# Other sides of the buffers in W2, another address of the leftover block, another order in the first microseconds

### Which function is being tuned?

```python
def _gc(x, adj, W, b):
    return adj @ (x @ W) + b
h = relu(_gc(x, adj, W1, b1))          # inside: x is jnp.maximum(_layernorm(x), 0.0)
h = relu(_gc(h, adj, W2, b2))
return _gc(h, adj, W3, b3)
# x (2708, 512), W1 (512, 1024), W2 (1024, 1024), W3 (1024, 512)
x = x + _L0_gnn_ref(h, adj, ...)
```

### What was edited?

Three edits. In pass 2's memory layout `left`, and with it `still_tail2` and `rep2` behind it, begins at the next multiple of 512 bytes from the start of the kernel's memory; before, it began at byte 125248, which is 320 bytes over such a multiple. In W2 the four buffers of X and the four of Y change places in chunk 1 (`sides`), in the plan and in both engines' drains. In pass 1, ScalarE's root and centre of the second x tile come after its cast of the first adjacency tile's second half instead of before, and VectorE's inverse of the second x tile after its low part of that half.

```diff
+def sides(chunk):
+
+    return (0, 4) if chunk % 2 == 0 else (4, 0)
...
     def drain_w2(g, ms):
         part = g.part
         spare = [("g", m if g.chunk == 0 else m % 2) for m in ms]
+        x, y = sides(g.chunk)
         p.count_drains(g, ms, 2 if part == 4 else 1)
-        finals = {1: [("e", 4 + m) for m in ms], 4: spare, 5: [("e", 4 + m) for m in ms],
-                  6: [("e", m) for m in ms]}.get(part)
-        needs = {0: [("e", m) for m in ms], 1: [("e", 4 + m) for m in ms], 3: [("e", 4 + m) for m in ms],
+        finals = {1: [("e", y + m) for m in ms], 4: spare, 5: [("e", y + m) for m in ms],
+                  6: [("e", x + m) for m in ms]}.get(part)
+        needs = {0: [("e", x + m) for m in ms], 1: [("e", y + m) for m in ms], 3: [("e", y + m) for m in ms],
                  4: spare}.get(part)
...
     left_at = 2 * HALF_ROWS + 2 * KF * HALF * 4
+    left_at += -left_at % BANK
     left = place("left", [P, 2, H], F32R, left_at)
...
# ScalarE, cut1
                                            scale=x_column(n, "scale")) \
                                 .then_inc(first_hi if m < KF - 1 else hi1_done, 1)
-                        root(1)
-                        centre(1)
                         return
...
                     act.copy(slot1(j, 0, a, j.chunk), raw1[:, j.raw % RAW1, a, 0:w]) \
                         .then_inc(hi1_done, 1)
+                    if j.a == 1:
+                        root(1)
+                        centre(1)
                     if j.chunk == 0 and j.n == 1:
...
# ScalarE, drain of part 0
                     ms, busy = a[1:3] if g.phase == "w2" else ((0, 1), a[1])
+                    x = sides(c)[0] if g.phase == "w2" else 0
...
                         if busy[i]:
-                            act.wait_ge(e_stored[m], busy[i])
+                            act.wait_ge(e_stored[x + m], busy[i])
                         act.wait_ge(group_done, g.done[m])
-                        act.copy(e(m, c), ps[:, g.banks[m], 0:WIDTH[c]]).then_inc(copied, 1)
+                        act.copy(e(x + m, c), ps[:, g.banks[m], 0:WIDTH[c]]).then_inc(copied, 1)
...
# VectorE, cut1
                 elif j.a == 1:
                     statistics(1)
-                    inverse(1)
...
                                       slot1(j, 0, a, j.chunk).bitcast(F32), ALU.subtract).then_inc(lo1_done, 1)
+                    if j.a == 1:
+                        inverse(1)
...
# VectorE, drain
-                    y = KF if w2 else 2
+                    x, y = sides(c) if w2 else (0, 2)
...
-                        X, Y = e(m, c), e(y + m, c)
+                        X, Y = e(x + m, c), e(y + m, c)
                         bank = ps[:, g.banks[m], 0:WIDTH[c]]
                         if part == 1:
-                            C = e(4 + m, c)
+                            C = e(y + m if w2 else 4 + m, c)
...
                             if part == 1:
-                                dve.wait_ge(e_stored[4 + m], busy[i])
+                                dve.wait_ge(e_stored[y + m if w2 else 4 + m], busy[i])
```

### What does the profiler show before the change?

The page is one execution under the profiler, slowest core; times in us unless marked ns, Lnnn a source line. Parts: engine busy times, 40 slices in busy tenths (PEclk is TensorE's granted clock), DMA queues, the critical chain, the costliest instruction groups (busy, mean ns, idle before and its releaser), DMA issues.

```text
span 1591.2 us, 20930 instructions
## 1 busy us (share of the span) xinstructions
PE 1581.1 (99%) x7674; PEld 1360.1 (85%) x7674; DVE 872.1 (55%) x1361; ACT 610.6 (38%) x1076; POOL 456.3 (29%) x417
## 2 busy tenths in 40 slices
PE   9999999999999999999999999999999999999999
PEld 7788889988889898989898989788898888888898
DVE  8973433256553443434564446564565538766856
ACT  5442222234433332323332333443455536454444
POOL 5863544336654000000000015345402214201302
PEclk9999999999999999999999999999999999999999
DMA  6975657644567554545455658884645336887866
GB/s 244 321 225 205 222 179 220 204 138 152 176 220 235 151 153 143 142 118 148 143 169 161 175 186 282 275 298 133 206 120 133 93 93 202 251 249 220 252 191 198
DMA packets 196628, 303.37 MB, mean 191 GB/s; under 512 B 22632, under 2 KB 92608, under 8 KB 196524
## 3 DMA queue, kind: packets, MB, share of 16 engines
q1 hardware_dynamic: 162268, 223.12, 47.1%
q0 software_dynamic: 12224, 43.16, 8.4%
q10 hardware_dynamic: 22032, 35.74, 6.3%
HBM read 219.44 MB, written 82.50 MB: 190 GB/s over the span
## 4 chain that ended last, share of the span: by engine, by line
PE 91%; DVE 5%; DMA 3%; ACT 1%; issue 0%; ACTq 0%; DVEq 0%
PE ps L1731 30%; PE ps L1733 30%; PE ps L1732 30%; DVE slots L1350 1%; PE ps L1824 1%; DVE still L1332 1%; DMA H<-parts 1%; DVE stats L1279 1%; DMA raw<-adjT 0%; DMA raw<-W 0%; DVE ring L1360 0%; DMA raw<-TS 0%; DMA P<-stage_b 0%; DMA raw<-T 0%; ACT slots L1099 0%
## 5 line engine op out<-in xcount | busy, mean ns | idle before, releaser
L1360 DVE TENSOR_TENSOR ring<-raw,ring 128x512 fp32r<-128x512 f32 (+1 forms) x562 | 404.7, 732 | 426.6 <-ACT ring L1131 424.1
L1131 ACT CAST ring<-raw 128x512 fp32r<-128x512 f32 (+1 forms) x562 | 321.3, 577 | 561.9 <-PE ps L1733 464.8
L1731 PE MATMUL ps<-slots,still 128*128 128x512 f32 (+1 forms) x504 | 183.6, 364 | 2.3 <-DVE slots L1350 1.4
L1733 PE MATMUL ps<-slots,still 128*128 128x512 f32 (+1 forms) x504 | 183.1, 363 | 0.0
L1732 PE MATMUL ps<-slots,still 128*128 128x512 f32 (+1 forms) x504 | 183.1, 363 | 0.0
L1733 PE MATMUL ps<-ring,even 128*128 128x512 f32 (+1 forms) x480 | 174.6, 364 | 0.0
L1732 PE MATMUL ps<-ring,even 128*128 128x512 f32 (+1 forms) x480 | 174.6, 364 | 0.0
L1731 PE MATMUL ps<-ring,even 128*128 128x512 f32 (+1 forms) x480 | 174.6, 364 | 0.0
L1587 POOL DMA_DIRECT2D prep<-P x40 | 26.4, 662 | 465.2 <-DMA P<-U 434.4
L1731 PE MATMUL ps<-ring,S 128*128 128x512 f32 (+1 forms) x420 | 153.0, 364 | 0.6 <-DVE ring L1360 0.6
L1733 PE MATMUL ps<-ring,S 128*128 128x512 f32 (+1 forms) x420 | 152.5, 363 | 0.0
(11 more groups left out here) (162 smaller groups left out, 2891.1 us busy)
## 6 DMA issues: line engine op xcount, KB each, us to landing
raw<-TS SPq DMA_DIRECT2D x160, 256.0 KB, 2.9
raw<-adjT SPq DMA_DIRECT2D x138, 256.0 KB, 3.1
raw<-adjT SPq DMA_DIRECT2D x41, 512.0 KB, 4.6
TS<-made SPq DMA_DIRECT2D x20, 1024.0 KB, 6.6
raw<-TS SPq DMA_DIRECT2D x80, 165.0 KB, 2.4
raw<-HS SPq DMA_DIRECT2D x50, 256.0 KB, 2.7
raw<-P SPq DMA_DIRECT2D x45, 256.0 KB, 4.0
raw<-adjT SPq DMA_DIRECT2D x68, 165.0 KB, 2.6
```

The source lines that it names most:

```text
L1131: act.copy(hi, src).then_inc(hi_done, 1)
L1360: dve.tensor_tensor(lo, src, hi.bitcast(F32), ALU.subtract).then_inc(lo_done, 1)
L1731: pe.matmul(out, st_hi, mv_hi, start=start, stop=False)
L1733: return pe.matmul(out, st_lo, mv_hi, start=False, stop=stop)
```

### What were the times without the change?

| | |
|---|---|
| median of 3 runs | 1592.18 us (1591.36 to 1593.42) |
| profiled execution, its own time | 1593.0 us |
| span of the profiled execution | 1591.2 us |
| TensorE busy (matmul) | 1581.1 us, 99% |
| VectorE busy | 872.1 us, 55% |
| ScalarE busy | 610.6 us, 38% |
| GpSimd busy | 456.3 us, 29% |
| DMA | 303.37 MB, mean 191 GB/s |
| granted TensorE clock | 1.0 |

### What was expected?

TensorE was taken to bound the kernel, busy 1581.1 of 1591.2 us, leaving some 10 us to win. The terms summed as 1592.18 - 1.5 - 0.4 + 0.2 = 1590.5 us, range 1588.7 to 1592.4 us.

### What happened to the run time?

New time over old: 0.9972, so close to no change.

| | before | after |
|---|---|---|
| median, 15 runs each | 1593.30 us (1591.36 to 1596.42) | 1589.09 us (1584.92 to 1590.77) |
| ratio, 95% interval | | 0.9972 (0.9964 to 0.998) |
| span of the profiled execution | 1591.2 us | 1587.7 us |

What follows compares the result with a forecast made beforehand.

Steps and rivals of the forecast that it cites:

- the store that W2's copy no longer waits for: W2's chunk 2: TensorE's 1.5 us wait for ScalarE's copy of part 0, itself behind a store, goes; 1.5 us off.
- the address of left: Leftover block: 512-wide matmuls with left take 395 ns, with odd 389; up to 0.9 us if address-caused, counted 0.4 us.
- what the new order wins at 10 us is waited for again: First microseconds: TensorE's 0.89 us idle shrinks, but VectorE's later work runs 0.4 us late; waits return by 74.86; 0.2 us lost.
- The strongest way to the slow side: Up to 75 us: VectorE's 0.4 us shifts GpSimd contention, over 3 us of waits, plus W2 store wait; about 1595 us; 0.04.

### Why was the prediction right or wrong?

The time forecast, 1590.5 us with a range of 1588.7 to 1592.4, held the measured 1589.09 us, and the direction was right. But the forecast was of 1.7 us less, and 4.2 us were measured, a ratio of 0.9972 (0.9964 to 0.998): the likeliest class was "within 0.2%" with 0.82, and the median fell into "faster by over 0.2%", which had 0.14. That the time still lay in the range is in part luck: the range was set out from 1592.18 us, the median of three runs, and over 15 runs the kernel before took 1593.30 us. Counted from 1592.18, a gain of 4.2 us would have been 0.7 us below the range.

The main cause of the measured gain is two terms of about the same size, and both act mainly on how fast matmuls follow one another. Moving the leftover tiles alone (left, with still_tail2 and rep2 behind it), with nothing else changed, gave a ratio of 0.9986 (0.9977 to 0.9995) and took pass 2 from 548.07 to 545.41 us; letting X and Y change places alone gave 0.9986 (0.9977 to 0.9994) and took W2's third chunk from 52.96 to 50.40 us. The order of the first microseconds alone gave 0.9996 (0.9987 to 1.0005). Together they make 0.32% of 1593 us, 5.1 us, beside 4.5 us for the whole change by its ratio, well within the intervals.

The steps below are judged by ten profiles, one each of the kernel before, the whole change, each of the three edits alone, and the whole change with left moved 256, 64 or 128 bytes further or with all tiles moved 64 or 128 bytes.

- **The forecast took 1.5 us off for the store that W2's copy no longer waits for.** The mechanism was right: the wait of 1.52 us is gone in every kernel in which X and Y change places. The size was too small: 2.56 us. TensorE's 330-wide matmuls behind that wait started 153.3 ns apart to the end of the chunk, and 150.0 ns without the wait; with the slower first two starts that is 1.0 us on top. The wait itself was 1.52, 0.86 and 0.80 us in the three kernels that had it, and the 1.0 us was there each time.
- **The forecast counted 0.4 us for the address of left, at most 0.9.** That was the term most out of size; the runs show 2.66 us. It was worked out from the leftover matmuls' own records, 6 ns more for each of 144 and 48 matmuls. The sum was wrong: 144 times 6 ns are the 0.9 us, and all 192 make 1.15. Measured, the leftover matmuls themselves are worth 1.07 us: 0.85 us in eight 512-wide blocks and 0.23 in four 330-wide ones. The other 1.6 us lie behind them, where the forecast put nothing: a 330-wide group that follows a slow leftover block stayed at 153.3 ns instead of 150.0 for all of its 120 matmuls (0.40 us, three times, and 0.20 us for one of 60), and 512-wide groups behind a slow block lost 0.01 to 0.05 us each, 0.2 us in all. The sign of it stood in the profile before: odd had a mean of 314 ns at 330 columns where the slots in pass 1 had 312, since two of its three groups were slow.
- **The forecast said that what the new order wins at 10 us is waited for again, and took 0.2 us as lost.** In kind right: VectorE's second half of the first tile was ready at 9.5 us instead of 10.9, the next tile's low part began 0.38 us later than before, TensorE waited 0.48 us for it, and in each of the seven profiles with the new order it waited again for still near 70 us, by 0.2 to 2.8 us (0.7 to 1.6 us in the three with the old one). The row was misread, though: in the kernel before, that wait of 0.7 us ended at 69.05 us, while at 74.86 us TensorE came only some 0.2 us late. In size neither a loss nor a gain is shown.
- **The strongest way to the slow side, growing collisions of VectorE and GpSimd up to 75 us,** is real as scatter: pass 1's first chunk took 118.7 us before, and 120.1, 120.9 and 121.3 us in three of the seven profiles with the new order, 117.5 to 118.5 in the other four. It did not decide the result.

The profiled execution shows 3.5 us and not 5.2 mainly because its third chunk of pass 1 fell into the slower pace. That pace shows no tie to an edit. All ten profiles began that chunk with starts 150.0 ns apart. In five of them (before, the change of places alone, the order alone, the whole change with left 64 bytes on and with all tiles 128 bytes on) it stayed so, in the other five it went to 153.3 some 25 matmuls later, at a wait of 0.6 or 0.9 us or without one as long as 0.15 us. A wait does not decide it alone: the kernel before waited 0.54 us there and kept its 150.0.

### What carries over to other kernels?

When TensorE is 99% busy, look at the distance between the starts of its matmuls group by group, and compare groups of the same shape: a group a few ns slower than its like is where time is left, even if no engine waits. Try stationary and moving tiles at the same place of a 256-byte grid (in this kernel stationary tiles 0 and 256 bytes over a multiple of 512 were fast, 64, 128 and 320 slow); rounding one address up was worth as much as removing a wait. And price a short wait of TensorE with what follows it: here 1.5 us of waiting cost 2.6.

### What did the runs show of the hardware?

- **TensorE has two paces for 330-wide matmuls, and keeps the one it falls into.** They are 150.0 and 153.3 ns from start to start, at a granted clock of 1.0; over 20 matmuls in a row without a wait the mean was one or the other, but for the few stretches where the pace changed. A slow leftover block put TensorE in the slower one every time (four groups in each of five kernels), a wait sometimes. In none of the ten profiles did it come back before matmuls of another width followed, which was up to some 490 matmuls later, 1.6 us in all. Behind a slow block or a wait 512-wide matmuls were some 233 ns apart for up to nine matmuls and then 226.7 again. Why, and what decides after a wait, stays open. The Trainium skill, "TensorE: Matmul & The Clock Gate", section "Back-to-back issue gap", gives columns divided by 2.4 GHz plus 2.5 ns as the gap of a single isolated matmul at the full clock, and about 131 ns per matmul at 512 columns for a stream of pairs of weight load and matmul. By the formula of the Trainium skill an estimate would be 215.8 ns at 512 columns and 140 ns at 330. This case agrees with neither figure: with a weight load before each float32r matmul, 226.7 and 150.0 ns were the fastest kept up, and the measurement decides.
- **The distance between tiles counts, not the absolute address.** With all tiles moved together by 64 or 128 bytes pass 2 stayed at 545.4 us; with left and still_tail2 (and rep2, which TensorE does not read) alone moved by as much it took 548.07 and 548.15. Whether it is the distance to the moving tile or to the stationary tile ahead was not separated. The moving tile is the likelier: in the first slow block of the kernel before, the 16 distances from its first start to the one behind its end were 230 to 236 ns, although from its second matmul on the stationary tile ahead was left or still_tail2 too, while behind the block 226.7 ns came back after six matmuls.
- **VectorE or GpSimd, who comes first holds the other up.** In the kernel after, VectorE's low part of still began at 57.60, 0.24 us before GpSimd's sum, and took 0.74 us, GpSimd's 1.65 (timeline):

```profile
57.60 0.74 DVE L1340 SCALAR_TENSOR_TENSOR still<-xin,spread,still 128x512 fp32r<-128x512 f32 x1
57.84 1.65 POOL L1547 TENSOR_TENSOR made<-raw 128x512 f32<-128x512 f32 x1 [3.73 <-DMA TS<-made]
```

  In the kernel before, the same operation began at 56.79, just after GpSimd's at 56.75, and took 1.80 us, GpSimd's 1.29:

```profile
56.75 1.29 POOL L1537 TENSOR_TENSOR made<-raw 128x512 f32<-128x512 f32 x1 [3.44 <-DMA TS<-made]
56.79 1.80 DVE L1332 SCALAR_TENSOR_TENSOR still<-xin,spread,still 128x512 fp32r<-128x512 f32 x1
```

  The Trainium skill, "SBUF — State Buffer", section "SBUF: two separate sides", says that the port pair the two engines share is an exclusive lock: a VectorE operation with two inputs in SBUF and a GpSimd operation that reads SBUF exclude each other, and whoever starts first has the pair for the whole instruction. By that rule, these rows agree: with GpSimd 0.04 us ahead VectorE lost some 1.06 us (1.80 against 0.74), and with VectorE 0.24 us ahead GpSimd lost some 0.36 us (1.65 against 1.29). Over the ten profiles the operation took 0.74 or 0.75 us in the 61 cases in which VectorE began first or GpSimd had no sum running, and 1.75 to 1.86 us in the 139 in which GpSimd's sum began before it or at most 0.03 us behind. So small shifts in the first 75 us decide which engine loses time, and pass 1's first chunk took anything from 117.5 to 121.3 us.
